# Loading expert results back in halves, and the last ones behind the last row load

### What is the reference?

```python
x = x + attn(layernorm(x), Wq, Wk, Wv, Wo, bo)          # causal, 16 heads of 8
h = layernorm(x).reshape(4096, 128)
probs = softmax(h @ gate_w.T)                            # 8 experts
topk_probs, topk_idx = top_k(probs, 2)
hidden = relu(einsum('th,ehf->tef', h, w1) + b1)         # f = 512
all_out = einsum('tef,efh->teh', hidden, w2) + b2
y = sum(take(all_out, topk_idx) * topk_probs[:, :, None], axis=1)
x = x + y
```

### What does the change do?

The results of batches 0 to 4 are loaded in two halves of 256 KB, one in each of ten slots: 48 and 49, 51 and 52, 54 and 55, 57 and 58, 60 and 61. Before, they were loaded whole in slots 48, 50, 53, 56 and 59. The results of batches 5 and 6, loaded before in slots 62 and 63, are loaded in slots 64 and 65, both halves one after the other; the row load of slot 70 is issued in slot 64, ahead of them. VectorE waits for both halves of a batch before its first add.

```diff
-RESULTS = [SLOT_ENDS[0] + n for n in (1, 3, 6, 9, 12)] + [SLOT_ENDS[1] + n for n in (-1, 0)]
+RESULTS = {SLOT_ENDS[0] + n: [(part // 2, part % 2)] for part, n in enumerate((1, 2, 4, 5, 7, 8, 10, 11, 13, 14))} \
+    | {SLOT_ENDS[1] + n: [(KNOWN + n - 1, 0), (KNOWN + n - 1, 1)] for n in (1, 2)}
...
-            def results_of(b, end):
+            def results_of(b, half, end):
 
                 for n in range(Y_RING):
                     sp.wait_ge(y_scattered[n], on_ring(n, end) * 16)
-                rows = token_y[b * CH * P * TOPK:(b + 1) * CH * P * TOPK, :].rearrange("(t p k) d -> p t (k d)", p=P, k=TOPK)
-                sp.dma_start(yg[b].rearrange("p t k d -> p t (k d)"), rows).then_inc(results_loaded[b], 16)
+                c0, n = half * CH // 2, CH // 2
+                t0 = b * CH + c0
+                rows = token_y[t0 * P * TOPK:(t0 + n) * P * TOPK, :].rearrange("(t p k) d -> p t (k d)", p=P, k=TOPK)
+                sp.dma_start(yg[b][:, c0:c0 + n, :, :].rearrange("p t k d -> p t (k d)"), rows).then_inc(results_loaded[b], 16)
...
-                if i in RESULTS:
-                    results_of(RESULTS.index(i), SLOT_ENDS[late_batch(RESULTS.index(i))])
+                for b, half in RESULTS.get(i, ()):
+                    results_of(b, half, SLOT_ENDS[late_batch(b)])
...
-                        dve.wait_ge(results_loaded[b], 16)
+                        dve.wait_ge(results_loaded[b], 2 * 16)
```

### Where does the old version spend its time?

How to read it: one execution, slowest core, us unless ns; L and a number is a source line. 1 busy time by engine, 2 the same in 40 slices (tenths; PEclk the granted TensorE clock), 3 DMA queues, 4 the chain that set the end, 5 groups by cost and what they waited for, 6 DMA issues and landing times.

```text
span 526.9 us, 14330 instructions
## 1 busy us (share of the span) xinstructions
PE 468.9 (89%) x4121; PEld 330.4 (63%) x4121; DVE 416.6 (79%) x1519; ACT 358.0 (68%) x782; POOL 286.2 (54%) x579
## 2 busy tenths in 40 slices
PE   3898999999999999999999999989787789999981
PEld 1644646656545555555565556459677689998971
DVE  6888888998998999899898898875656555557865
ACT  7476777767767876876877858875546457776750
POOL 5513454454666766666667665725555555545532
PEclk9859999999999999999999999999999899999997
DMA  7324233133233233233233325812122222225553
GB/s 226 127 85 132 70 101 105 52 105 100 71 110 114 73 102 115 79 100 111 85 99 117 92 81 172 232 46 64 52 71 78 82 67 74 70 83 176 178 171 101
DMA packets 49453, 54.92 MB, mean 104 GB/s; under 512 B 6563, under 2 KB 41553, under 8 KB 49376
## 3 DMA queue, kind: packets, MB, share of 16 engines
q1 hardware_dynamic: 44736, 45.18, 29.6%
q0 software_dynamic: 4320, 8.47, 4.8%
q10 hardware_dynamic: 320, 0.36, 0.2%
HBM read 34.96 MB, written 17.90 MB: 100 GB/s over the span
## 4 chain that ended last, share of the span: by engine, by line
PE 54%; DVE 26%; ACT 6%; issue 6%; another core or an unknown queue 4%; DMA 3%; POOL 1%; ACTq 1%; POOLq 0%; SPq 0%; DVEq 0%
PE psO L1046 11%; DVE psS L1360 9%; PE psS L1009 8%; PE psT L1208 7%; DVE maxs L1363 6%; PE psM L1219 5%; PE psO L1219 5%; PE psT L1022 4%; PE psS L1208 2%; ACT PT L822 2%; PE psS L1198 2%; PE psS L1012 1%; DVE xn L1289 1%; DVE maxs L1360 1%
## 5 line engine op out<-in xcount | busy, mean ns | idle before, releaser
L822 ACT ACTIVATE PT<-psT 128x512 f32<-128x512 f32 x320 | 172.4, 597 | 70.7 <-PE psO L1046 45.8
L1360 DVE CUSTOM_DVE_ANT_0 psS<-mask_row,psS 128x512 f32<-128x512 bf16 (+1 forms) x232 | 142.8, 624 | 27.5 <-PE psS L1009 27.3
L1009 PE MATMUL psS<-Ks,Qs 96*128 96x128 bf16 (+3 forms) x512 | 134.2, 310 | 11.4 <-DVE maxs L1363 6.4
L598 POOL TENSOR_SCALAR_AFFINE_SELECT PT<-PT 128x512 f32<-128x512 f32 x124 | 76.7, 633 | 70.2 <-ACT PT L822 68.4
L706 POOL DMA_INDIRECT token_y<-Qs,y_row x71 | 70.9, 998 | 75.9 <-DVE Qs L1761 41.8
L1022 PE MATMUL psT<-Qs,Ks 108*128 108x384 bf16 (+3 forms) x512 | 109.0, 299 | 2.8 <-ACT PT L822 2.1
L1009 PEld LDWEIGHTS psS<-Ks,Qs 96*128 96x128 bf16 x512 | 50.6, 99 | 56.3 <-DVE maxs L1363 25.4
L629 POOL DMA_INDIRECT sorted_x<-xn,place x64 | 63.2, 987 | 30.8 <-issue 11.3
L1363 DVE TENSOR_REDUCE maxs<-psS 128x2 f32<-128x512 f32 (+3 forms) x120 | 76.2, 671 | 3.3 <-PE psS L1012 2.6
L1046 PE MATMUL psO<-PT,Vs 128*32 128x512 f32 (+3 forms) x1024 | 75.8, 436 | 0.5 <-ACT PT L822 0.5
L1022 PEld LDWEIGHTS psT<-Qs,Ks 108*128 108x128 bf16 x512 | 44.0, 97 | 30.0 <-ACT PT L822 9.9
(11 more groups left out here) (260 smaller groups left out, 749.8 us busy)
## 6 DMA issues: line engine op xcount, KB each, us to landing
Qs<-q_parts SPq DMA_DIRECT2D x96, 96.0 KB
Ks<-k_parts SPq DMA_DIRECT2D x95, 96.0 KB
xs_t<-sorted_x SPq DMA_DIRECT2D x71, 65.0 KB
w_sb<-in_L_ffn_w SPq DMA_DIRECT2D x16, 256.0 KB
k_parts<-kparts SPq DMA_DIRECT2D x8, 384.0 KB, 3.2
q_parts<-qparts SPq DMA_DIRECT2D x8, 384.0 KB, 3.4
x_all<-in_L_attn_x SPq DMA_DIRECT2D x8, 256.0 KB, 4.9
v_all<-token_y SPq DMA_DIRECT2D x4, 512.0 KB
```

The lines of the kernel that those rows point to most:

```text
L598: pool.affine_select(out=square, in_=square, compare_op=ALU.is_ge, fill=0.0, base=0, pattern=[[0, GH], [1, P]], channel_multiplier=-1).the ...
L822: act.activation(PT[:, n * T:(n + 1) * T], psT[:, bank, :], ACT.Exp).then_inc(prob_done[bank], 1)
L1009: last = pe.matmul(psS[:, bank, c0:c0 + n], Qs[0:QK_ROWS, g, h, j * P:n], Ks[0:QK_ROWS, g, h, 0:n], start=True, stop=alone)
L1360: dve.tensor_tensor_reduce(src, mask_row[:, (CH - 1 - j) * P:], src, 1.0, NEG, ALU.add, ALU.max, maxs[:, par, j, h:h + 1]).then_inc(scores ...
```

### How fast was the old version?

| | before |
|---|---|
| time, median of 3 runs | 508.35 us (507.99 to 508.76) |
| span of the profiled execution | 526.9 us |
| PE busy | 468.9 us (89%) |
| VectorE (DVE) busy | 416.6 us (79%) |
| ScalarE (ACT) busy | 358.0 us (68%) |
| GpSimd (POOL) busy | 286.2 us (54%) |
| stretch 481 to 485 us: PE, DVE, ACT, POOL busy | 4.00, 3.71, 3.12, 1.96 us of 4 |
| stretch 509 to 513 us: PE, DVE, ACT, POOL busy | 2.75, 1.26, 1.42, 0.98 us of 4 |

### What did the forecast say?

The prediction took PE as busy nearly all of each slot and VectorE as equally full. Waits of 5.9 us, some 5 us lost after slack, minus 2.4 us gained, gave +2.6 us: 510.9 us, range 507.0 to 513.2.

### What happened to the run time?

Change in run time: +0.6%.

The kernel after takes 510.47 us (median of 8 runs, 509.19 to 512.25); the kernel before, run beside it, 508.07 us (median of 8, 506.26 to 508.76). The ratio is 1.006, 95% interval 1.0045 to 1.0076: slower by 2.3 to 3.9 us (3.0 us by the ratio, 2.4 us by the two medians).

What follows compares the result with a forecast made beforehand.

Steps and rivals of the forecast that it cites:

- VectorE has no slack in these slots, so a wait is lost almost whole: Slots of 1.93 us: VectorE is full for 3.7 of 4 us, so its waits for results are lost almost whole.
- The second half arrives 1.4 us late for batch 1: First add of batch 1, at 482.86 us: its second half lands at 484.3 us, a wait of 1.4 us.
- Batches 2, 3 and 4 wait 1.1, 1.1 and 0.8 us: First adds of these batches: waits for second halves of 1.1 us each for 2 and 3, 0.8 us for 4.
- Batch 0 waits 1.2 us, some of it hidden: First add of batch 0: a wait of 1.2 us, some perhaps hidden in an existing gap near 477 us.
- Sum of the waits 5.9 us, about 5 us of it lost: Adds of batches 0 to 5: waits sum to 5.9 us, some 5 us of it lost after slack.
- The row loads ahead of batches 5 and 6 give 2.4 us back: Last turns: loading all rows ahead of those results removes TensorE idle times of 2.12 and 0.3 us, -2.4 us.
- Batch 5 waits 0.3 us in its new place: Batch 5, issued at slot 64 and added at 67: a wait of about 0.3 us.
- The rival, that the queue issues 1.3 us earlier and no add waits, 506.0 us: Sync queue: second halves issued about 1.3 us earlier, only the 2.4 us gain stays; faster by over 0.2% given 0.19.

### Why was the prediction right, and which of its terms were mis-sized?

The main cause of the slowdown: the second half of a batch's results is issued only two slots ahead of the slot whose first add waits for both halves, and that is too late. A slot is one block of 128 rows, and its copy is the VectorE instruction that adds b2 to the slot's product; the time from one copy to the next is what a slot takes. For batch 1 the half was issued at 462.54 us, VectorE wanted it at 464.68 us, and it landed in time for an add at 466.31 us; the copies of the two slots around are 3.28 us apart in place of 1.90 us. With the half loads as the only change the kernel took 511.81 us against 508.6 us. With both halves of batches 1 to 4 one slot earlier than in the kernel after, and nothing else changed, it took 508.05 us, and with both halves of batches 0 to 4 back in the slots of the whole loads 507.3 us.

The prediction was 510.9 us (507.0 to 513.2); measured 510.47 us, beside 508.07 us for the kernel before. Its steps:

- **VectorE has no slack in these slots, so a wait is lost almost whole: right.** The wait of 1.63 us lengthened its slot by 1.38 us, that of 1.23 us by 0.99 us (2.75 against 1.76 us).
- **The second half arrives 1.4 us late for batch 1: right** (1.63 us). It was forecast from a queue that issues 2.4 us after the slot's copy, and a landing of 3.2 us. Measured: issue 1.85 us after it (462.54 - 460.69), landing 3.8 us. Two errors that cancel. The 2.4 us was a reading of one profile: in a second profile of the kernel before, the whole loads stand 1.86 or 1.87 us behind their slot's copy too. And the 3.8 us is the slowest of eight halves whose median is 2.8 us; with the half loads alone the same half landed after 2.8 us and the wait was 0.73 us. So the size of this term came out near by luck.
- **Batches 2, 3 and 4 wait 1.1, 1.1 and 0.8 us: one wrong, one right, one half right.** Batch 3 waited 1.23 us. Batch 2 did not wait: its half was issued at 469.40 us, landed after 2.8 us, and the add stood at 472.19 us, 2.79 us after the issue. Batch 4 waited 0.26 us, and the interval into slot 64 grew from 2.24 to 2.85 us.
- **Batch 0 waits 1.2 us, some of it hidden: too large.** It waited 0.41 us, and none of it shows against the kernel before, which waited 0.18 us itself: the interval into slot 52 is 2.72 us before and 2.73 us after. The gap that was taken as given there goes with this wait: in the only kernel where batch 0 does not wait (both halves issued in slot 48, as the whole load was), the interval is 2.23 us.
- **Sum of the waits 5.9 us, about 5 us of it lost: too large.** The six waits add up to 4.32 us in the kernel after, and the stretch of slots 50 to 66 grew by 2.66 us in the profiles; the half loads alone cost 3.2 us in time.
- **The row loads ahead of batches 5 and 6 give 2.4 us back: the mechanism right, the size not.** The turns' waits of 2.12 and 0.3 us are gone, but slots 66 to 68 shrank only from 6.32 to 5.30 us, 1.0 us. The kernel after differs by this part alone from that with the half loads alone, and is 1.3 us faster (510.47 against 511.81 us, not run side by side). The kernel with this part and the halves in pairs was 1.6 us faster than the kernel before, but 0.75 us of the gain in its profile lies in slots 50 to 66 and belongs to the pairs. Two things were missed. The size was read from one execution, and another of the same kernel shows 1.40 and 0.40 us. And another gap lies under the stall: in the kernel with the halves in pairs TensorE still idles 1.16 us in slot 68, at a time when it awaits no load, and the interval is 3.42 us, against 1.9 us for a usual slot.
- **Batch 5 waits 0.3 us in its new place: too small, with no cost of its own to be seen.** It waited 0.79 us in the kernel after, 0.47 us with the halves in pairs and 1.00 us with them one slot earlier, and the interval into slot 68 was 3.41, 3.42 and 3.31 us: it does not grow with the wait. In none of the three is batch 5 in time, so what the interval would be then is not shown; with the loads in their old place, where batch 5 is in time, it was 2.84 us with the half loads alone.
- **The rival, that the queue issues 1.3 us earlier and no add waits, 506.0 us: did not come.** The queue was earlier than forecast for batches 0 to 2, by 0.5 us or so, and that was enough for batch 2 alone. The smaller loads are not the reason: the whole loads of the kernel before are issued just as early in its second profile.

The total was therefore near, in part by luck, as the net of two oversized terms: 5 - 2.4 = +2.6 us forecast, against +3.2 us for the half loads, -1.3 us for the new place on top of them, and +2.4 us by the medians (+3.0 us by the ratio) for both. The profiles place 1.5 us of the whole in the slots; where the rest lies was not settled, as the part ahead of the slots differs from one execution to the next by more than that: the first copy stands at 352.37 and 354.86 us in the two profiles of the kernel before.

A page of the Trainium skill bears on the landing time. "DMA: Bandwidth & Descriptors", section "Anatomy of one DMA — SWDGE (gpsimd) path", puts one DMA, of the GpSimd path, at about 2.0 us plus its bytes over 436 GB/s. Applied to these loads, which the sync engine issues, that is an estimate of 2.6 us for 256 KB and 3.2 us for 512 KB. The halves measured 2.6 to 4.4 us here, the whole loads 4.0 to 6.0 us, from issue to landing. The quickest halves agree with the estimate, the other halves and all whole loads are above it, and the measurement decides: the one of 3.8 us made the longest wait of the kernel after. The same page of the Trainium skill, section "Rules for kernel authors", says to issue a DMA early and wait for it late, so that the fixed setup cost overlaps; this case agrees: slots 50 to 66 took 34.31 us with the second half issued two slots ahead of its use, and 31.71 us with three.

What stays open: what holds slot 68 when no load is awaited in it, and why slot 52 takes 2.7 us when batch 0 waits by as little as 0.18 us. No run was made for it. Every fourth slot's interval is longer (56, 60, 64, 68), which is where the engines read the next word of expert numbers, but that is only a coincidence seen in the rows. Nor is it known why single halves take 3.4 to 4.4 us when most take 2.8 us.

### What carries over to other kernels?

Where a load is split into parts and the consumer has one wait for all of them, the lead that counts is that of the last part, and an early first part gains nothing. (A wait for each part by itself was not tried.) Compare that lead (issue to first use) with the slowest landing in the trace, not the median: here 2.14 to 2.8 us of lead stood against landings of 2.6 to 3.8 us. And a stall that is to be removed should be sized over several slots and from more than one execution, since another gap may lie under it.

### What did the runs show of the hardware that was not expected?

- Landing times spread widely at equal size: the 256 KB halves of batches 0 to 3 take 2.7 us at the least, 2.8 us as a rule and 3.8 us at the most in the kernel after, and up to 4.4 us with the half loads alone; back to back in the old slots they took 2.6 to 3.0 us.
- Two halves issued back to back were in sooner than one whole load. In the kernel before (second profile) the 512 KB of batch 0, issued at 452.89 us, kept VectorE waiting until 457.30 us, 4.41 us later; as two halves from 453.56 us on they were there for an add at 457.71 us, 4.15 us later, that did not wait.
- A small load issued behind a large one can land late. The last row load of the kernel before, 65 KB, issued 1.22 us behind a 512 KB load, kept TensorE waiting until 5.06 us after its issue. With the half loads alone, the last row load was used without a wait 2.25 us after its issue (492.23 to 494.48 us).
- One profiled execution can carry a disturbance that no timed run shows: the first profile of the kernel before had a span of 526.9 us with 21.5 us of waits of ScalarE and VectorE put down to a releaser called remote, and the second, of the same kernel, 506.9 us. A difference of two spans would have told a gain of 17.1 us for a change that costs 2.4 us.
